# Third attention in single score banks, and a group's normalisation one head later

### Which function is being tuned?

```python
# first and second attention (the second with low-rank q and k)
attn = scale * jnp.einsum('bhqd,bhkd->bhqk', q, k)
attn = jnp.where(causal[None, None], attn, -jnp.inf)
attn = jax.nn.softmax(attn, axis=-1)
ans = jnp.einsum('bhqk,bhkd->bhqd', attn, v)
...
# third attention, no mask: KPH = 4
scores = jnp.einsum('bhsk,bhtk->bhst', Q[..., :KPH], K) / math.sqrt(KPH)
attn = jax.nn.softmax(scores, axis=-1)
ao = jnp.einsum('bhst,bhtv->bhsv', attn, V)
```

### What was edited?

In the third attention the scores by query go in 16 chunks of 512 keys, in place of 8 of 1024, to the three single banks that the causal attentions use, and the scores by key to their three banks in place of two. `bank_of` names the bank of each chunk; as 16 is no multiple of 3, chunk 15 takes the bank of chunk 13. `bank_back` is how many chunks before the same bank was last used, on which the waits are built. Each query tile then has two maxima, which `combine_max` joins once per head as in the causal attentions. TensorE no longer waits ahead of the third attention for all query and key projections to be taken (`part1`). In all attentions VectorE normalises a group one head later, after the maxima of the first batch.

```diff
--- before.py
+++ after.py
@@ -87,7 +87,8 @@
             self.probs_ring = 9
             self.adds = 3
         else:
-            self.by_query = [[(i, 0, 4), (i, 4, 4)] for i in range(TB)]
+            self.by_query = [[(i, 4 * c, 4)] for i in range(TB) for c in range(2)]
+            self.maxima = 2
 
             self.by_key = [[(j, 4 * half, 4, 2 * half + j % 2)] for two in range(0, TB, 2) for half in range(2)
                            for j in range(two, two + 2)]
@@ -101,8 +102,11 @@
 
 
 
-        self.banks = 3 if causal else 2
-        self.query_chunks = len(self.by_query)
+        self.bank_of = [c % 3 for c in range(self.chunks)]
+        if self.chunks % 3 == 1:
+            self.bank_of[-1] = 1
+        self.bank_back = [next(d for d in range(1, 9) if self.bank_of[c - d] == self.bank_of[c])
+                          for c in range(self.chunks)]
 
     def pv_before(self, n, c):
 
@@ -204,18 +208,12 @@
         w_sb["k_b"] = sb("sb_k_b", [P, H, D // H])[RANK:P]
         w_eff = [sb("wq_eff", [P, D]), sb("wk_eff", [P, D])]
 
-        wide = [ctx.enter_context(nc.psum_tensor(f"wide{i}", [P, 2 * CH], F32)) for i in range(2)]
-        bank = [w[:, CH * i:CH * (i + 1)] for w in wide for i in range(2)]
-        bank += [ctx.enter_context(nc.psum_tensor(f"bank{i}", [P, CH], F32)) for i in range(4, 8)]
+        bank = [ctx.enter_context(nc.psum_tensor(f"bank{i}", [P, CH], F32)) for i in range(8)]
+        S1 = [bank[0], bank[1], bank[6]]
+        S2 = [bank[2], bank[3], bank[5]]
         SUM = bank[4]
         OUT = bank[7]
         neg_ps = bank[7][0:PARTS * TB, 0:P // 2].bitcast(BF16)
-
-        def s1_of(a, c):
-            return [bank[0], bank[1], bank[6]][c % 3] if a.causal else wide[c % 2]
-
-        def s2_of(a, c):
-            return [bank[2], bank[3], bank[5]][c % 3] if a.causal else [bank[5], bank[6]][c % 2]
 
         def qx_of(a):
             return qk[:, :, 0, :]
@@ -455,10 +453,7 @@
                     n = RING * turn + slot
                     whole_m, rest_m = neg_max[:, slot, :], neg_rest[:, slot % 2, :]
                     ge(pool, f"neg_ps_{L}", n - 3)
-                    if a.causal:
-                        apart(f"neg_max_{L}", n + 1)
-                    else:
-                        apart(f"max_taken_{L}", a.query_chunks * (n + 1))
+                    apart(f"neg_max_{L}", n + 1)
                     nc.gpsimd.tensor_copy(neg_parts[:, slot, 0, :], whole_m).then_inc(sem(f"neg_parts_{L}"), 1)
                     pool.wait_ge(sem(f"neg_parts_{L}"), 4 * n + 1)
                     nc.gpsimd.tensor_tensor(rest_m, whole_m, neg_parts[:, slot, 0, :], ALU.subtract
@@ -636,7 +631,7 @@
                             act.wait_ge(sem(f"scores_k_{L}"), C * n + c + 1)
                             ge(act, f"pv_{L}", a.pv_before(n, c))
                             nc.scalar.activation(probs[:, (C * slot + c) % a.probs_ring, :],
-                                                 s2_of(a, c)[:], ACT.Exp, scale=a.scale
+                                                 S2[a.bank_of[c]][:], ACT.Exp, scale=a.scale
                                                  ).then_inc(sem(f"probs_{L}"), 1)
                         if k == 0 and not is_last(turn, slot, 1):
                             rows(turn + (slot + 1) // RING, (slot + 1) % RING)
@@ -782,21 +777,17 @@
                 def find_max(turn, slot, c):
 
                     n = RING * turn + slot
-                    s1 = s1_of(a, c)
-                    dve.wait_ge(sem(f"scores_q_{L}"), a.query_chunks * n + c + 1)
-                    if c == 0 and a.causal:
+                    s1 = S1[a.bank_of[c]]
+                    dve.wait_ge(sem(f"scores_q_{L}"), C * n + c + 1)
+                    if c == 0:
                         ge(dve, f"neg_max_{L}", n - 3)
-                    elif c == 0:
-                        ge(dve, f"neg_parts_{L}", 4 * (n - 3))
-                    if not a.causal:
-                        ins = nc.vector.tensor_reduce(neg_max[:, slot, c:c + 1], s1[:], AX.X, ALU.max, negate=True)
-                    elif a.query_diagonal(c):
+                    if a.query_diagonal(c):
                         ins = nc.vector.tensor_reduce(tile_max[:, slot, 4 * c:4 * c + 4, 0],
                                                       s1[:].rearrange("p (t k) -> p t k", k=P), AX.X, ALU.max)
                     else:
                         at = 0
                         for i, first, count in a.by_query[c]:
-                            which = 1 + first // 4
+                            which = (1 if a.causal else 0) + first // 4
                             ins = nc.vector.tensor_reduce(tile_max[:, slot, i, which:which + 1],
                                                           s1[:, at:at + P * count], AX.X, ALU.max)
                             at += P * count
@@ -804,7 +795,7 @@
 
                 def combine_max(turn, slot):
                     n = RING * turn + slot
-                    dve.wait_ge(sem(f"max_taken_{L}"), a.query_chunks * (n + 1))
+                    dve.wait_ge(sem(f"max_taken_{L}"), C * (n + 1))
                     ge(dve, f"neg_parts_{L}", 4 * (n - 3))
                     nc.vector.tensor_reduce(neg_max[:, slot, :], tile_max[:, slot, :, 0:a.maxima], AX.X, ALU.max,
                                             negate=True).then_inc(sem(f"neg_max_{L}"), 1)
@@ -825,21 +816,20 @@
                 if L == 0:
                     dve.wait_ge(sem("constants"), CONSTANTS)
                 for n in range(a.ahead):
-                    for c in range(a.query_chunks):
+                    for c in range(C):
                         find_max(0, n, c)
-                    if a.causal:
-                        combine_max(0, n)
+                    combine_max(0, n)
 
                 def head(turn, slot):
                     n = RING * turn + slot
+                    for k, batch in enumerate(a.batches):
+                        if not is_last(turn, slot, a.ahead):
+                            for c in batch:
+                                find_max(turn + (slot + a.ahead) // RING, (slot + a.ahead) % RING, c)
+                        if k == 0 and ends_group(n - 2):
+                            normalise((n - 1) // a.group - 1)
                     if not is_last(turn, slot, a.ahead):
-                        ahead = (turn + (slot + a.ahead) // RING, (slot + a.ahead) % RING)
-                        for c in range(a.query_chunks):
-                            find_max(*ahead, c)
-                        if a.causal:
-                            combine_max(*ahead)
-                    if ends_group(n - 1):
-                        normalise(n // a.group - 1)
+                        combine_max(turn + (slot + a.ahead) // RING, (slot + a.ahead) % RING)
 
                 over_heads(dve, head)
                 normalise(NH // a.group - 1)
@@ -1035,37 +1025,32 @@
                 def ends_group(n):
                     return n >= 0 and n % a.group == a.group - 1
 
-                def scores_by_query(turn, slot, step):
-
-                    n = RING * turn + slot
-                    c, part = (step, 0) if a.causal else divmod(step, 2)
-                    blocks = a.by_query[c] if a.causal else a.by_query[c][part:part + 1]
-                    s1 = s1_of(a, c)
-                    if step == 0:
+                def scores_by_query(turn, slot, c):
+                    n = RING * turn + slot
+                    s1 = S1[a.bank_of[c]]
+                    if c == 0:
                         name, value = a.loaded(n)
                         pe.wait_ge(sem(name), value)
-                    if part == 0:
-                        ge(pe, f"max_taken_{L}", a.query_chunks * n + c + 1 - a.banks)
+                    ge(pe, f"max_taken_{L}", C * n + c + 1 - a.bank_back[c])
                     first = True
                     if a.query_diagonal(c):
                         mm(s1[:], ident16[:], mask16[:].rearrange("p t k -> p (t k)"), start=True, stop=False,
                            skip_group_check=True)
                         first = False
-                    at = CH * part
-                    for i, k0, count in blocks:
+                    at = 0
+                    for i, k0, count in a.by_query[c]:
                         ins = mm(s1[:, at:at + P * count], qx_of(a)[a.query_rows(n), a.place(n)[1], P * i:P * (i + 1)],
                                  kx_of(a)[a.query_rows(n), a.place(n)[1], P * k0:P * (k0 + count)], start=first, stop=True,
                                  skip_group_check=not first)
                         at += P * count
-                    if a.causal or part == 1:
-                        ins.then_inc(sem(f"scores_q_{L}"), 1)
+                    ins.then_inc(sem(f"scores_q_{L}"), 1)
 
                 def scores_by_key(turn, slot, c):
                     n = RING * turn + slot
-                    s2 = s2_of(a, c)
+                    s2 = S2[a.bank_of[c]]
                     if c == 0:
```

(4 more changed lines are left out.)

### What did one profiled run look like?

The page is one execution under the profiler, slowest core; times in us unless marked ns, Lnnn a source line. Parts: engine busy times, 40 slices in busy tenths (PEclk is TensorE's granted clock), DMA queues, the critical chain, the costliest instruction groups (busy, mean ns, idle before and its releaser), DMA issues.

```text
span 1367.4 us, 24467 instructions
## 1 busy us (share of the span) xinstructions
PE 1203.6 (88%) x8804; PEld 636.5 (47%) x8872; DVE 874.9 (64%) x1856; ACT 803.5 (59%) x1528; POOL 260.8 (19%) x764
## 2 busy tenths in 40 slices
PE   5899999997999879999998688888888888889996
PEld 3465666675677536666665211111111111147774
DVE  2878888734334677778884687777777777213336
ACT  5376767652233536667666437777777777752333
POOL 7234333310000223334333300000000000000000
PEclk8799999996899989999999759999999999988998
DMA  3535231100000154431220311232000000000001
GB/s 91 143 83 125 78 104 53 37 2 1 1 0 1 27 137 100 107 81 41 59 85 3 53 27 32 30 46 32 14 10 15 14 14 5 2 1 1 1 1 31
DMA packets 39285, 57.67 MB, mean 42 GB/s; under 512 B 8726, under 2 KB 14310, under 8 KB 38910
## 3 DMA queue, kind: packets, MB, share of 16 engines
q1 hardware_dynamic: 39166, 56.11, 17.4%
HBM read 30.81 MB, written 24.64 MB: 41 GB/s over the span
## 4 chain that ended last, share of the span: by engine, by line
PE 50%; DVE 22%; issue 15%; POOL 6%; ACT 4%; DMA 2%; SPq 0%; POOLq 0%; ACTq 0%; DVEq 0%
PE bank L1104 13%; DVE neg_max L792 11%; PE wide L1056 10%; PE bank L1208 8%; PE wide L1198 8%; DVE tile_max L800 4%; PE bank L1071 2%; ACT probs L638 2%; PE wide L1071 2%; DVE tile_max L794 2%; DMA qk<-qk_parts 1%; PE bank L1056 1%; POOL probs L506 1%; PE bank L1190 1%; DVE x L865 1%
## 5 line engine op out<-in xcount | busy, mean ns | idle before, releaser
L638 ACT ACTIVATE probs<-bank 128x512 f32<-128x512 f32 x704 | 403.5, 597 | 148.2 <-PE bank L1071 147.2
L1056 PE MATMUL wide<-qk 96*128 96x128 bf16 (+3 forms) x1408 | 320.5, 318 | 55.7 <-DVE neg_max L792 27.3
L792 DVE TENSOR_REDUCE neg_max<-wide 128x1 f32<-128x1024 f32 x256 | 301.4, 1219 | 91.4 <-PE wide L1056 91.2
L1104 PE MATMUL bank<-probs,v_head 128*32 128x512 f32 (+3 forms) x3328 | 302.5, 453 | 0.0
L1071 PE MATMUL bank<-qk 64*128 64x512 bf16 (+3 forms) x960 | 252.6, 328 | 42.9 <-ACT probs L638 41.5
L638 ACT ACTIVATE probs<-wide 128x512 f32<-128x512 f32 x384 | 212.8, 604 | 110.8 <-PE wide L1071 110.7
L1056 PEld LDWEIGHTS wide<-qk 96*128 96x128 bf16 (+1 forms) x1408 | 111.9, 98 | 273.3 <-issue 137.7
L800 DVE TENSOR_REDUCE tile_max<-wide 128x1 f32<-128x384 f32 (+2 forms) x384 | 172.3, 502 | 7.7 <-PE wide L1056 0.3
L700 ACT ACTIVATE probs<-wide,sb_b 128x512 f32<-128x512 f32 x128 | 80.8, 683 | 158.2 <-PE wide L1198 158.0
L1104 PEld LDWEIGHTS bank<-probs,v_head 128*32 128x32 f32 x3328 | 139.7, 109 | 52.7 <-issue 28.0
L957 DVE SCALAR_TENSOR_TENSOR acc<-bank,gate,acc 128x128 f32<-128x128 f32 x256 | 72.0, 344 | 134.5 <-PE bank L1208 134.0
(11 more groups left out here) (136 smaller groups left out, 911.0 us busy)
## 6 DMA issues: line engine op xcount, KB each, us to landing
qk<-qk_parts SPq DMA_DIRECT2D x64, 288.0 KB
qk_parts<-q_parts SPq DMA_DIRECT2D x48, 192.0 KB, 3.0
qk_parts<-k_parts SPq DMA_DIRECT2D x48, 192.0 KB, 4.0
qk<-qk_parts SPq DMA_DIRECT2D x32, 144.0 KB
qk_parts<-q_parts SPq DMA_DIRECT2D x24, 96.0 KB, 3.1
qk_parts<-k_parts SPq DMA_DIRECT2D x24, 96.0 KB, 4.2
sb_w<-in_w SPq DMA_DIRECT2D x8, 256.0 KB
sb_w<-in_w SPq DMA_DIRECT2D x2, 1024.0 KB
```

The lines of the kernel that those rows point to most:

```text
L638: nc.scalar.activation(probs[:, (C * slot + c) % a.probs_ring, :], s2_of(a, c)[:], ACT.Exp, scale=a.scale).then_inc(sem(f"probs_{L}"), 1)
L792: ins = nc.vector.tensor_reduce(neg_max[:, slot, c:c + 1], s1[:], AX.X, ALU.max, negate=True)
L1056: ins = mm(s1[:, at:at + P * count], qx_of(a)[a.query_rows(n), a.place(n)[1], P * i:P * (i + 1)], kx_of(a)[a.query_rows(n), a.place(n)[1], ...
L1104: ins = mm(SUM[Q * quarter:Q * (quarter + 1), q:q + P * count], v_head_of(a)[:, slot, j, :], probs[:, (C * slot + c) % a.probs_ring, at:at ...
```

### How fast was the old version?

| | |
|---|---|
| median of three runs | 1366.84 us (1366.3 to 1368.07) |
| the profiled execution's own time | 1369.2 us |
| its span | 1367.4 us |
| granted TensorE clock, mean | 0.942 |
| PE busy | 1203.6 us (88%) |
| DVE busy | 874.9 us (64%) |
| ACT busy | 803.5 us (59%) |
| POOL busy | 260.8 us (19%) |
| chain that ended last: PE, DVE, issue | 50%, 22%, 15% |
| exponentials into `probs`, L638, all attentions | 1088 instructions, 616.3 us |
| maxima of 1024 keys, L792, third attention | 256 listed, 301.4 us |

### What was expected?

It saw VectorE and ScalarE both waiting about 0.7 us per third-attention batch during TensorE's value products, and VectorE as the new floor. Sum: 1366.8 - 41 + 2 - 2 = 1326 us, 8 times in 10 between 1310 and 1350 us.

### Faster or slower?

Run time went down by 5.1%.

The changed kernel takes 1299.8 us (median, 1297.3 to 1300.9) against 1367.45 us before; the ratio is 0.9491, 95% interval 0.9465 to 0.9518. That is faster than forecast, and outside the range.

The account below looks back on a forecast made before the run.

Parts of the forecast that it names:

- the exponentials' bank: Third attention: a third bank lets ScalarE hold 1.7 us of work, cutting idle time from 0.75 to 0.15 us.
- the maxima's banks: Third attention, risk: three small banks hold 1.8 us against 2.3 us; if VectorE starves, about 1376 us; slower 0.05.
- 0.15 us of idle time per batch: Third attention: ScalarE holds 1.7 us of exponentials against 1.86 us until the next scores, instead of idling 0.75 us.
- a head of the third attention: Third attention: a head goes from about 12.3 to 11.0 us, saving 1.3 us, or 41 us over 32 heads.
- ScalarE's batches: Third attention, per head: three batches of 2.55 us and one of 3.05 us, plus 0.4 us of small work.
- The floor on VectorE: Third attention: 9.6 us of maxima and 0.18 us for the combination, given as about 10.1 us per head.
- the causal attentions: First two attentions: VectorE no longer waits 1.56 us for the sums, but only 0 to 3 us are gained.
- The start of the third attention: Ahead of the third attention's first head: three heads of maxima cost 2 us more.
- The maxima of 512: Third attention on VectorE: 16 maxima of 512 come every 0.60 us, 9.6 us against 9.1 us for 8 of 1024.
- The seam of the ring: Third attention: chunk 15 reuses chunk 13's bank, so one batch per head keeps nearly the old wait, 3.05 us against 2.55.

### Why was the prediction off?

The kernel got 68 us faster, from 1367.45 to 1299.8 us, where 41 us were forecast, with a range down to 1310 us. The direction held, and so did the exponentials' bank as one half of the mechanism; the maxima's banks were the other half, and two terms were too small.

**Main cause, foreseen in part.** The third attention's scores now have three PSUM banks on each side, so that VectorE and ScalarE hold more work for the 1.07 us in which TensorE does value products. VectorE's stop of 0.67 us per batch shrinks to about 0.1 us (0.24 us once per head and 0.71 us once per group of four), ScalarE's of 0.75 us to 0.43 us in most batches. With the third attention's part of the change alone (everything but the later normalisation) the kernel took 1309.3 us, 57 us less than before (ratio 0.9552). Both sides are needed: with the exponentials back on two banks it took 1342.2 us, with the maxima on two banks 1367.5 us, no less than before. The prediction told the gain as that of the exponentials' bank and took the maxima's banks for a risk. The run with two banks for the maxima shows that with chunks of 512 there is no gain without three banks for them, and the run with two for the exponentials shows that they are worth about 20 us even without the other bank (378.5 us over the third attention's heads, against 398.0 us). The prediction also gave ScalarE 0.15 us of idle time per batch; it kept 0.43 us, as a batch now lasts about as long as VectorE's four maxima (4 x 0.60 us) and its short stop.

**First term that was mis-sized: a head of the third attention.** It was put at 12.3 us before and 11.0 us after, 41 us over 32 heads. The trace has 12.44 us before and 10.63 us after, 58.0 us. 4 us of the difference are the "before". The prediction took every batch at 3.02 us, but one in each head takes 3.32 us (the next pair of maxima behind the one at 905.23 us starts at 908.55 us), so that an ordinary head takes 12.40 us; four heads with one group's end took 50.3 us.

```profile
...
908.55 2.35 DVE L792 TENSOR_REDUCE neg_max<-wide 128x1 f32<-128x1024 f32 x2 [0.96 <-PE wide L1056]
...
```

12 us are the "after": the sum was built from ScalarE's batches (three of 2.55 us, one of 3.05 us) and then 0.4 us of small work was added, which makes 11.1 us and not 11.0. Measured are 2.92, 2.51, 2.49 and 2.50 us, 10.4 us. Of the 0.7 us between, 0.4 us are the small work, which costs nothing in an ordinary head since ScalarE's idle time takes it up; the long batch was put 0.13 us too high and the other three 0.15 us together. The end of a group and the normalisation behind it add 1.2 us to four heads. The floor on VectorE was named as 10.1 us, but its own terms, 9.6 and 0.18 us, make 9.8 us. The ordinary head is 0.6 us above that: with an unbroken ring of banks it took 10.27 us, 0.15 us less, and the other 0.5 us are stops of 0.1 to 0.2 us, one after each of TensorE's four runs of value products.

**Second term that was mis-sized: the causal attentions.** 0 to 3 us were forecast, 11.8 us came, ahead of the third attention. The step that failed was to price VectorE's wait for the sums by the 3.2 us that TensorE's matmuls had stood idle for VectorE in 245 us. Most of TensorE's waiting is booked on its weight loads, as the waits of the kernel before show for 85 to 275 us (us in total, times, longest):

```profile
...
PEld wide L1056 <- DVE tile_max L794: 13.9, 26, 0.7
...
PEld bank L1056 <- DVE tile_max L800: 10.3, 25, 0.5
...
PE wide L1056 <- DVE tile_max L794: 3.2, 13, 0.3
...
```

and of the changed kernel:

```profile
...
PEld bank L1042 <- DVE tile_max L791: 11.7, 38, 0.3
...
PEld bank L1037 <- DMA qk<-qk_parts: 5.6, 4, 2.6
...
PE bank L1037 <- DMA qk<-qk_parts: 3.9, 3, 2.3
...
```

24.2 us of weight loads waited for the maxima before, and 11.7 us on the line that answers do now. What that is worth is seen in the pace: in the last eight of an attention's 15 pairs of heads, and in the third, two heads take 14.83 us in place of 15.33 us. The normalisation alone gave the same 14.82 us. From the fourth to the seventh pair hardly anything was gained: both kernels take 15.4 to 16.0 us there, and one pair of the first attention takes 17.1 us now in place of 15.4 us, as the loads of q and k, which were just in time, are now late (TensorE's matmuls wait 3.9 us for them in this stretch). What holds these pairs at 15.4 us or more was not tried. The heads of the first attention gained 3.4 us and those of the second 6.2 us. The other 2.2 us of the 11.8 us lie ahead of the first attention's heads (0.9 us) and between the two attentions (1.3 us); what moved them was not tried, and the kernel with the later normalisation alone does not show them.

**What held, and what did not.** The start of the third attention was forecast to cost 2 us more for three heads of maxima in smaller pieces; it cost 1.7 us. In that is whatever the removed wait for the projections gave, which was not tried alone; the first maximum starts 38.2 us after the second attention's last exponential before and 37.9 us now. The maxima of 512 were put at 0.60 us apart, and so they are where nothing holds them (four in 2.48 us); with the short stops it is 0.63 us on average (243.7 us for 389). The Trainium skill, "VectorE: DVE Perf Modes", section "The TRN2 errata — SBUF-src ops pay a fixed extra latency per instruction", gives an operation that reads PSUM as 120 cycles and one per element at 0.96 GHz, from which I estimate 658 ns for 512 columns and 1192 ns for 1024; the traces have 684 and 1219 ns for one, 26 and 27 ns more, and the measurement decides. The seam of the ring (chunk 15 on chunk 13's bank) did not hold: it was put at 0.5 us per head, and its batch is in fact 0.42 us longer than the others, but without it the heads took only 5.6 us less, 0.17 us each.

### What carries over to other kernels?

When one engine fills buffers for two others in a fixed order, count for each of the two how long what it holds lasts against the longest stretch in which the filler does something else, and give both enough: here three banks for the maxima with two for the exponentials were worth about 20 us, three for the exponentials with two for the maxima nothing (two banks of 512, half the room that the maxima had before), and three for both 58 us. Price the new state by the floor of the engine that will then be busiest, plus the waits that this engine itself keeps (here 9.8 us and 0.6 us in an ordinary head), and do not add the small work of engines that will have idle time. And read a TensorE wait on both of its rows, matmuls and weight loads, and check it against the pace from one head to the next, since neither row says what the wait costs.

### What did the runs show of the hardware?

- How long TensorE's clock stays low after the second attention differs from kernel to kernel, by as much as a small change is worth. Around the start of the third attention it stood at 0.50 (1.2 GHz) up to about 815 us in the kernel before and up to about 830 us with the later normalisation alone, in the kernel before it had fallen after TensorE waited 5.5 us for the first loads of q and k; the heads of the third attention took 398.0 and 404.9 us, while steady batches were 3.02 us in both. At the upper level (2.4 GHz) the score matmuls of 512 columns by query start 0.22 us apart (902.01 and 902.23 us in the kernel before), each together with one by key, whose operands lie in other rows:

```profile
...
902.01 0.38 PE L1056 MATMUL wide<-qk 36*128 36x512 bf16 x1
902.02 0.38 PE L1071 MATMUL bank<-qk 64*128 64x512 bf16 x1
...
```

By the Trainium skill, "TensorE: Matmul & The Clock Gate", section "Wait — 56ns, not 53.3ns?", 512 columns take 215.7 ns from start to start at the higher clock and 426.7 ns at the lower; the trace agrees with the first. What decides how long the clock stays low at this place was not tried.
- The time of the later normalisation alone scattered between 1358.4 and 1367.9 us over ten runs, at mean granted clocks of 0.942 and 0.929; the shorter runs have the higher clock. Its gain of 0.5% is thus clear only in the comparison of all runs.
